# A graph layer's node stage: labels compared in place with a table of node numbers that GpSimd advances

### Which function is being tuned?

```python
mid0 = w0 * e0 * sh0                                      # messages of the edges, e0 = f0[edge_src]
mid1 = w3 * jnp.einsum('eum,em->eu', e1, sh1) / jnp.sqrt(3.0)
mid2 = w1[:, :, None] * e0[:, :, None] * sh1[:, None, :]
mid3 = w2[:, :, None] * e1 * sh0[:, :, None]
cnt = jnp.clip(segment_sum(ones, edge_dst), 1.0)
smean = lambda v: segment_sum(v, edge_dst) / cnt
...
conv = jnp.concatenate([out_s, out_v], axis=1)            # linear maps of the means, times a
x = _layernorm(x + sc + alpha * conv)                     # sc = x0 @ Wsc0, x1 @ Wsc1, times a
```

### What does the change do?

GpSimd no longer subtracts the first node of a tile from the labels of the window's rows (`lab`, 6 elements a partition). It keeps two tables `cols` of node numbers, one for even and one for odd groups, 2 x 128 elements a partition, and adds 1024 to one of them at the start of each step from the third on; the add waits only for `hot` of two groups before. VectorE compares the labels in `win` with the table, and waits itself for the window's loads.

```diff
-        lab = sb("lab", [P, 2, 2, WC_ROWS])
+        cols = sb("cols", [P, 2, 2, P])
...
                 if group_alive(i, b, 0):
 
+                    if group_has(i, b, 2):
+                        pool.wait_ge(hot_ready, groups(i, b, 2))
+                        nc.gpsimd.tensor_scalar(cols[:, b0], cols[:, b0], float(2 * GROUP * P),
+                                                None, ALU.add).then_inc(cols_ready, 1)
+
...
-                    pool.wait_ge(win_in[b], 16 * GROUP * (i + 1))
-                    if group_has(i, b, 2):
-                        pool.wait_ge(hot_ready, groups(i, b, 2))
-                    nc.gpsimd.tensor_tensor(
-                        lab[:, b0], win[:, b, :, :, LABEL],
-                        tile_base[:, bass.ds((RING * i + b) * 2, 2)].unsqueeze(2)
-                        .broadcast_to([P, 2, WC_ROWS]), ALU.subtract).then_inc(lab_ready, 1)
...
+            pool.wait_ge(iotas_ready, 6)
+            for b in range(2):
+                nc.gpsimd.tensor_tensor(
+                    cols[:, b], column[:].unsqueeze(1).broadcast_to([P, 2, P]),
+                    tile_base[:, 2 * b:2 * b + 2].unsqueeze(2).broadcast_to([P, 2, P]), ALU.add
+                ).then_inc(cols_ready, 1)
             node_steps(pool, step)
...
-                    dve.wait_ge(lab_ready, groups(i, b))
+                    dve.wait_ge(cols_ready, groups(i, b))
+                    dve.wait_ge(win_in[b], 16 * GROUP * (i + 1))
                     if group_has(i, b, 2):
                         dve.wait_ge(agg_done, groups(i, b, 2))
                     nc.vector.tensor_tensor(
-                        hot[:, b0].rearrange("p k c e -> p (k c) e"),
-                        column[:].unsqueeze(1).broadcast_to([P, 2 * WC_ROWS, P]),
-                        lab[:, b0].rearrange("p k c -> p (k c)").unsqueeze(2)
-                        .broadcast_to([P, 2 * WC_ROWS, P]), ALU.is_equal).then_inc(hot_ready, 1)
+                        hot[:, b0], cols[:, b0].unsqueeze(2).broadcast_to([P, 2, WC_ROWS, P]),
+                        win[:, b, :, :, LABEL:AW].broadcast_to([P, 2, WC_ROWS, P]), ALU.is_equal
+                    ).then_inc(hot_ready, 1)
```

More of the change, by code:

```diff
@@ L290, in gnn_kernel @@
         xa_ready = sem("xa_ready")
-        lab_ready = sem("lab_ready")
+        cols_ready = sem("cols_ready")
         hot_ready = sem("hot_ready")
```

### Where does the old version spend its time?

The page is one execution under the profiler, slowest core; times in us unless marked ns, Lnnn a source line. Parts: engine busy times, 40 slices in busy tenths (PEclk is TensorE's granted clock), DMA queues, the critical chain, the costliest instruction groups (busy, mean ns, idle before and its releaser), DMA issues.

```text
span 1042.3 us, 30481 instructions
## 1 busy us (share of the span) xinstructions
PE 979.7 (94%) x9120; PEld 849.1 (81%) x9120; DVE 920.5 (88%) x2979; ACT 714.9 (69%) x2257; POOL 738.4 (71%) x907
## 2 busy tenths in 40 slices
PE   4869999999999999999999998999999999999993
PEld 3658888888888888888888887988888888888883
DVE  3848999999999999999999997999999999999995
ACT  2425555555555555555555554899999999999997
POOL 6736666666666667666666662879888888889883
PEclk9969999999999999999999999999999999999997
DMA  4853444444444444444444444899999999999992
GB/s 130 205 156 105 113 115 123 115 109 120 120 113 114 123 109 119 114 123 114 112 124 113 115 113 126 241 279 288 294 290 297 290 289 286 292 286 301 290 296 104
DMA packets 86814, 186.68 MB, mean 179 GB/s; under 512 B 17438, under 2 KB 47930, under 8 KB 86651
## 3 DMA queue, kind: packets, MB, share of 16 engines
q1 hardware_dynamic: 67707, 148.91, 46.0%
q0 software_dynamic: 18944, 35.81, 16.4%
HBM read 119.71 MB, written 64.95 MB: 177 GB/s over the span
## 4 chain that ended last, share of the span: by engine, by line
DVE 38%; issue 29%; PE 17%; POOL 12%; DMA 2%; ACT 1%; SPq 0%; DVEq 0%; POOLq 0%; ACTq 0%
DVE msg L923 8%; DVE z L917 8%; PE ps L735 7%; DVE qprod L890 7%; DVE gat L896 6%; POOL xa L601 5%; PE ps L745 4%; DVE sha L883 3%; DVE msg L911 3%; POOL xa L597 3%; DVE mid L905 2%; PE ps L724 2%; POOL res L620 2%; POOL lab L609 1%; DMA starts_dram<-starts 1%
## 5 line engine op out<-in xcount | busy, mean ns | idle before, releaser
L560 POOL DMA_INDIRECT gat<-turned,src_now x196 | 188.4, 961 | 147.5 <-POOL src_now L549 79.9
L560 POOL DMA_INDIRECT gat<-spread,src_now x196 | 185.5, 946 | 65.1 <-issue 64.2
L790 ACT ACTIVATE z<-ps 128x65 f32<-128x65 f32 x392 | 88.2, 225 | 155.9 <-PE ps L686 155.9
L735 PE MATMUL ps<-win,hot 60*128 60x162 f32 x2352 | 189.1, 306 | 1.9 <-ACT agg L821 0.2
L686 PE MATMUL ps<-wy,mid 128*128 128x161 f32 x784 | 184.3, 317 | 0.0
L830 ACT ACTIVATE fin<-res,shift,rstd 128x160 f32<-128x160 f32 x392 | 172.2, 511 | 15.4 <-DVE shift L1110 13.7
L735 PEld LDWEIGHTS ps<-win,hot 60*128 60x128 f32 x2352 | 165.7, 186 | 19.4 <-issue 11.0
L684 PE MATMUL ps<-wy,mid 128*128 128x97 f32 x784 | 162.3, 289 | 5.9 <-DVE msg L923 5.9
L923 DVE SCALAR_TENSOR_TENSOR msg<-ps,sha,z 128x161 f32<-128x161 f32 x392 | 151.0, 385 | 14.0
L620 POOL TENSOR_TENSOR res<-agg,pre 128x640 f32<-128x640 f32 x98 | 151.5, 1546 | 10.2 <-ACT agg L821 8.9
L684 PEld LDWEIGHTS ps<-wy,mid 128*128 128x128 f32 x784 | 123.6, 191 | 30.1 <-issue 6.2
(11 more groups left out here) (99 smaller groups left out, 1892.9 us busy)
## 6 DMA issues: line engine op xcount, KB each, us to landing
win<-rows SPq DMA_DIRECT2D x392, 114.6 KB, 4.9
rows<-msg SPq DMA_DIRECT2D x98, 326.0 KB
xin<-x_g SPq DMA_DIRECT2D x98, 322.0 KB, 6.2
out<-fin SPq DMA_DIRECT2D x49, 640.0 KB, 7.1
gat<-turned,src_now POOLq DMA_INDIRECT x196, 2.6
gat<-spread,src_now POOLq DMA_INDIRECT x196
eas<-ea_t SPq DMA_DIRECT2D x5, 512.0 KB, 8.7
wt<-weights SPq DMA_DIRECT2D x1, 769.0 KB, 4.3
```

Of the source, the lines that this page charges most:

```text
L560: pool.indirect_dma_start(out=gat[:, j, first:first + of.shape[1]], out_offset=None, in_=of, in_offset=bass.IndirectOffsetOnAxis(ap=src_no ...
L735: last = nc.tensor.matmul(agg_ps[b1][:, 2 * h + k, 0:SW], hot[side(h), b1, k, c, :], win[side(h), (b - 1) % RING, k, c, 0:SW], start=c == ...
```

### How long did it take before?

| | before |
|---|---|
| median of the runs | 1046.75 us |
| profiled execution, its time | 1043.99 us |
| profiled execution, its span | 1042.3 us |
| TensorE (PE) busy | 979.7 us, 94% |
| VectorE (DVE) busy | 920.5 us, 88% |
| GpSimd (POOL) busy | 738.4 us, 71% |
| ScalarE (ACT) busy | 714.9 us, 69% |

### What did the forecast say?

It took the serial loop `res`, both `xa`, `hot` as the bound: 3.73 + 0.40 for the add = 4.13 us a group against 3.91, 0.22 x 98 = 21.5 us more, about 1068 us, 8 in 10 between 1050 and 1085.

### Faster or slower?

Slower: a run takes 2.5% more time than it did.

| | before | after |
|---|---|---|
| median of the runs | 1046.83 us (10 runs, 1040.98 to 1050.22) | 1073.58 us (10 runs, 1069.95 to 1075.33) |
| ratio, 95% interval | | 1.0254 (1.0234 to 1.0275) |
| span of the profiled execution | 1042.3 us | 1072.1 us |
| TensorE busy | 979.7 us | 994.5 us |
| VectorE busy | 920.5 us | 888.5 us |

A forecast was written before the change was run, and what follows sets the result against it.

The forecast's parts named there:

- `hot` on VectorE and GpSimd's tensor operations exclude each other: Node stage: `hot` and GpSimd's tensor operations do not overlap, so `res`, both `xa` and `hot` form a 3.73 us loop.
- puts an add of 256 elements into the same serial loop: GpSimd, each step: the add joins the loop of `res`, both `xa` and `hot`, 3.73 + 0.40 = 4.13 us a group.
- The add costs 0.3 to 0.55 us, likeliest 0.4: GpSimd in the node stage: estimate of what the 256-element add adds per group in the pipeline; no row had its price.
- A serial sum on GpSimd, with VectorE set aside because it needs less time a group: Node stage: `res`, both `xa`, `hot` and the add summed to 4.13 us; VectorE alone needs 2.24 plus 0.8 us.
- `lab` and its wait out of GpSimd are worth 0.1 to 0.15 us a group: GpSimd in the node stage: removing `lab` and its wait for the window's load saves 0.1 to 0.15 us a group.
- The window is there in time for VectorE: VectorE ahead of `hot`: the window it now waits for itself is there over a us earlier as a rule.
- The strongest way to the other side, that the add runs beside `hot`, with 1034 us: Node stage: only TensorE's 3.77 us a group is left, about 1034 us; faster by over 1% was given 0.08.
- TensorE's own 3.77 us a group: TensorE in the node stage: 3.91 us a group less its 12 us of idle time over 87 groups.

### Why was the prediction near, and which of its steps failed?

The main cause of the measured outcome, 1073.58 us against 1046.83, is the add that GpSimd makes at the head of each step, ahead of `xa`: put alone into the kernel before, on a table that nobody reads, it took 1073.45 us. Its cost doesn't follow its length: with half of it the changed kernel took 1072.88 us. It moves `xa` behind `hot`, and so closes a loop over two groups (large `xa`, transposes, matmuls, `pre` to `coef`, `hot`, small and large `xa`) of 8.36 us, 4.18 us a group. Read in the same way, from one large `xa` to the next, the kernel before needed 3.92. (4.18 - 3.92) x 98 groups is 25 us; 26.75 were measured. Single groups of the changed kernel take 4.06 and 4.30 us by turns; with half the add they take 3.96 and 4.40, and the sum stays 8.36.

- *The time.* 1068 us were forecast, with 1050 to 1085 as the range, and 4.13 us a group. It was 1073.58 us and 4.15 to 4.18 us. The size came out close partly by luck: two of the terms behind it were wrong and cancelled.
- *`hot` on VectorE and GpSimd's tensor operations exclude each other.* Right for `xa` and `res`, which have two inputs in SBUF. Not right for the add. The small `xa`, of 0.40 us, took 0.66 in the changed kernel, waiting for `hot`.
- *"puts an add of 256 elements into the same serial loop".* This is the step that failed. The add isn't in series with `hot`: `hot` took 0.96 us whether it began 0.2 or 0.5 us after the add. Only when the add was rewritten with two inputs did `hot` wait for its end (1.16 us); then the whole series did bind, at 4.26 to 4.29 us in nearly every group, and the kernel took 1078.92 us.
- *The add costs 0.3 to 0.55 us, likeliest 0.4.* It lasts 0.85 us, and 0.92 from its start to that of the small `xa`. The forecast left the add twice too short and counted 0.8 us of `hot` in series that were mostly hidden.
- *A serial sum on GpSimd, with VectorE set aside because it needs less time a group.* The loop that binds isn't GpSimd's alone; it runs through TensorE and VectorE. With the add halved, the small `xa` grew by just what the add lost, 0.32 us. With 0.39 us more work on VectorE, 20% idle as it was, the changed kernel took 1089.19 us, and the kernel before 1044.56 with the same work and 1043.74 without it.
- *`lab` and its wait out of GpSimd are worth 0.1 to 0.15 us a group.* Not seen in the time. With `lab` kept beside the add the time was 1073.45 us, with `lab` gone 1073.58; in the traces a group took 4.22 us with it, where GpSimd's own sequence set the pace, and 4.18 without. And with neither, it was 1083.77 us: TensorE was 98% busy for 100 us, then the kernel fell into a pattern in which `shift`, 4 elements, stood 1.5 us behind `res`. `lab`, 6 elements, behind `hot`, seems to have kept `res` from starting first; that was read from the trace and not tested.
- *The window is there in time for VectorE.* Right: no wait ahead of `hot` shows in the stage.
- *The strongest way to the other side, that the add runs beside `hot`, with 1034 us.* Its condition came true, its time didn't. It took TensorE's own 3.77 us a group to be the only loop left and missed that the add also turns round the order of `hot` and `xa`.

The Trainium skill says in "SBUF — State Buffer", sections "Who interferes with whom" and "Summary: rules for kernel authors", that a VectorE instruction with two inputs in SBUF contends with a GpSimd instruction that reads SBUF, and that the second to start is blocked until the first is done. The traces agree for GpSimd's two-input operations, in both directions: where the add was rewritten with two inputs, `hot` ends 0.82 us after it, and in the changed kernel the small `xa` ends 0.26 us after `hot`. For the one-input add that started first they don't: in the changed kernel `hot` took 0.95 to 0.98 us in all its 98 instances, most of which began 0.23 to 0.49 us after an add of 0.85 us. There the measurement decides.

### What carries over to other kernels?

Where two engines share a path and a third loops back to them, ask of an added instruction not only how long it is but which operation it lets through first: here half the add cost as much as the whole (1072.88 and 1073.58 us, 1046.83 before). Two ways test it cheaply: halve the added work, and lengthen an engine that looks idle; if the first brings nothing and the second costs, the idle engine is part of the loop. Taking a tiny instruction away can be a change of order as well, and a fast stretch of 100 us doesn't show that the pattern holds.

### What was not expected of the hardware?

Three rows of the changed kernel (shortest/median/longest in ns, then when):

```profile
L1106 DVE TENSOR_TENSOR hot<-cols,win x98: 951/959/976, 646.7 to 1051.0; 128x768 f32<-128x768 f32 x98
L595 POOL TENSOR_SCALAR cols<-cols x96: 847/848/1509, 647.7 to 1046.5; 128x256 f32<-128x256 f32 x96
L622 POOL TENSOR_TENSOR cols<-column,tile_base x2: 613/616/619, 626.1 to 626.7; 128x256 f32<-128x256 f32 x2
```

- GpSimd's add of an immediate to 256 float32 elements took 0.85 us, and to 128 elements 0.53 us. An addition of two inputs with 256 results took 0.61 and 0.62 us at the filling of the tables, and 0.71 to 0.74 us in nearly every step of the stage. One input was slower than two.
- VectorE's comparison with two inputs in SBUF ran beside that one-input add, 0.96 us, when the add had begun at least 0.24 us earlier. Where it began only 0.12 to 0.16 us after the add (the kernel with both `lab` and the add), it took 1.05 to 1.08 us and ended 1.20 to 1.22 us after the add's start. As it ends 0.82 us after whatever held it up, an estimate is that the add held it up for its first 0.4 us only, of 0.85. In the other order, when the add began while comparisons were running, the add took 1.51 us instead of 0.85 and ended 0.73 us after them.
- An operation of 4 elements on VectorE (`shift`, two inputs in SBUF) took 1.51 us instead of 0.15 behind a GpSimd operation of 640 elements.
